# The last 55 scatter columns of a graph sort moved beside the norm, the weight products and the projection that follow it

**Trace summary.** One profiled execution on the slowest core, in us unless ns is written; L12 is line 12 of the kernel. 1 busy time (PEld: TensorE's weight loads), 2 busy tenths in 40 slices (PEclk: granted clock), 3 DMA queues, 4 the chain that ended last, 5 costly groups with the idle time before them and its releaser, 6 DMA issues. The chain is left out here.

```text
span 8544.1 us, 114189 instructions
## 1 busy us (share of the span) xinstructions
PE 5992.5 (70%) x20290; PEld 3702.7 (43%) x20291; DVE 3966.5 (46%) x11102; ACT 1286.7 (15%) x3711; POOL 4509.9 (53%) x4694
## 2 busy tenths in 40 slices
PE   4723887878845826664558767867677677677798
PEld 4722333333324714433447653336344344344576
DVE  6572445454451045667761015554444445445333
ACT  2201000000001211220012220002101001001333
POOL 1774776767727524766746116740674674673000
PEclk9999656555557968876777886559777777777899
DMA  0001334343335722332321433320332332332000
GB/s 29 2 2 53 104 105 105 105 104 104 104 79 186 239 60 87 104 85 83 104 70 29 146 116 104 104 70 0 112 105 58 113 105 57 115 105 55 14 15 22
DMA packets 427361, 718.08 MB, mean 84 GB/s; under 512 B 131403, under 2 KB 277918, under 8 KB 427230
## 3 DMA queue, kind: packets, MB, share of 16 engines
q0 software_dynamic: 211936, 512.30, 22.0%
q1 hardware_dynamic: 215294, 204.22, 7.7%
HBM read 643.62 MB, written 72.57 MB: 84 GB/s over the span
## 5 line engine op out<-in xcount | busy, mean ns | idle before, releaser
L882 PE MATMUL bank<-ag_rows,ag_hot 128*128 128x256 f32 x5824 | 2830.4, 600 | 898.6 <-DVE ag_hot L929 310.7
L882 PEld LDWEIGHTS bank<-ag_rows,ag_hot 128*128 128x128 f32 x5824 | 1274.6, 267 | 2414.2 <-issue 1054.3
L806 POOL DMA_INDIRECT ag_rows<-sage_table,ag_idx x1248 | 1183.9, 949 | 947.6 <-ACT ag_idx L791 583.4
L806 POOL DMA_INDIRECT ag_rows<-gcn_table,ag_idx x1248 | 1186.2, 951 | 524.9 <-issue 369.9
L939 DVE TENSOR_TENSOR ACC<-ACC,bank 128x256 f32 x1456 | 608.9, 418 | 1432.9 <-PE bank L882 1244.9
L939 DVE TENSOR_TENSOR ODD<-ODD,bank 128x256 f32 x1456 | 607.4, 417 | 442.3 <-PE bank L882 439.5
L200 POOL DMA_INDIRECT rec_dram_dst<-out_rec,slot x391 | 424.9, 1087 | 279.8 <-DVE slot L405 160.9
L806 POOL DMA_INDIRECT es_rows<-k_table,es_idx x416 | 394.5, 948 | 336.3 <-ACT es_idx L791 216.6
L929 DVE TENSOR_SCALAR ag_hot<-iota,rec_dst 128x128 f32<-128x128 f32 x2496 | 527.9, 300 | 37.0 <-issue 36.5
L806 POOL DMA_INDIRECT at_rows<-v_table,at_idx x416 | 394.8, 949 | 199.5 <-issue 120.0
L806 POOL DMA_INDIRECT ag_rows<-w_table,ag_idx x416 | 394.9, 949 | 192.4 <-issue 124.6
(11 more groups left out here) (433 smaller groups left out, 7817.8 us busy)
## 6 DMA issues: line engine op xcount, KB each, us to landing
rt_w<-in_L_ffn_w SPq DMA_DIRECT2D x132, 512.0 KB
rt_w<-in_L_ffn_Wd SPq DMA_DIRECT2D x36, 1024.0 KB
ag_rows<-gcn_table,ag_idx POOLq DMA_INDIRECT x1248
ag_rows<-sage_table,ag_idx POOLq DMA_INDIRECT x1248
rt_x<-L_sent SPq DMA_DIRECT2D x102, 128.0 KB
L_returned<-rt_out SPq DMA_DIRECT2D x102, 128.0 KB
sage_table<-T SPq DMA_DIRECT2D x3, 3200.0 KB
L_sent<-zeros SPq DMA_DIRECT2D x1, 8448.0 KB
```

The costliest lines, as they stand in the source:

```text
L806: nc.gpsimd.indirect_dma_start(rows[:, j * stride:j * stride + D], None, table[:, :], bass.IndirectOffsetOnAxis(ap=idx_ring[:, j:j + 1], a ...
L882: nc.tensor.matmul(c.bank[j % banks][:, 0:D], hot[:, q * P:(q + 1) * P], rows[:, q * D:(q + 1) * D], start=True, stop=True).then_inc(s["pr ...
```

**Starting point.**

| what | value |
|---|---|
| time, median of 3 runs (lowest to highest) | 8571.36 us (8548.83 to 8573.58) |
| profiled execution: time, span | 8545.85 us, 8544.1 us |
| busy over the span: PE, DVE, POOL | 70%, 46%, 53% |
| scatters of the first sort: count, first and last start | 391, 168.2 and 711.1 us |
| last VectorE instruction of the first sort starts | 620.98 us |
| gathers from the GCN table: count, mean of one | 1248, 951 ns |
| 900 to 1000 us (first aggregation): PE busy, granted clock, gathers | 81.68 us, 0.65, 81 |

**Computes.**

```python
def gcn_layer(x, src, dst, deg_inv_sqrt, W, b):
    h = x @ W
    norm = deg_inv_sqrt[src] * deg_inv_sqrt[dst]
    msg = h[src] * norm[:, None]
    out = jax.ops.segment_sum(msg, dst, num_segments=N_NODES)
    return out + b
...
x = x + _L0_gnn_ref(_layernorm(x, axis=-1), edge_index, W1, b1, W2, b2, W3, b3)   # three gcn_layer in a row
...                                                                               # seven more layers
```

**Patch.** The sort scatters only columns 0 to 335 in its own block. Columns 336 to 351 (16) are scattered beside the norm, 352 to 363 (12) beside the weight products, and 364 to 390 (27) beside the projection. Each of those blocks now has GpSimd work, and waits for the landing of its share. The fetch of the records moves to the end of SyncE's program in `project`, behind the stores of the table. Also, the two DMAs of the key list count on a semaphore `wc` of their own, so `digits(0)` waits for the keys alone, and `records(0)` waits for the other two lists.

```diff
 EARLY = 240
+SORTED = 42 * CB
+NORMED = SORTED + 16
+WEIGHED = NORMED + 12
...
                     for dst, src in zip(held, order.sources):
-                        sp.dma_start(dst[0:P - 1, 0:ES], src[0:full].rearrange("(p t) -> p t", p=P - 1)).then_inc(read.sem, 16)
-                        sp.dma_start(dst[P - 1:P, 0:E - full], src[full:E].rearrange("(p t) -> p t", p=1)).then_inc(read.sem, 16)
+                        sig = s["wc"] if b == 0 and dst is held[0] else read
+                        sp.dma_start(dst[0:P - 1, 0:ES], src[0:full].rearrange("(p t) -> p t", p=P - 1)).then_inc(sig.sem, 16)
+                        sp.dma_start(dst[P - 1:P, 0:E - full], src[full:E].rearrange("(p t) -> p t", p=1)).then_inc(sig.sem, 16)
...
                 sp.wait_ge(s["stored"].sem, s["stored"].at(32))
-                fetch(c, sp, both[0])
...
-                scatter(c, pool, both[0], 0, ES, s["slot_out"])
-                pool.sem_inc(s["scattered"].sem, 1)
+                scatter(c, pool, both[0], 0, SORTED, s["slot_out"])
...
                 def digits(b):
-                    v.wait_ge(lists_read[b].sem, lists_read[b].at(96))
+                    if b == 0:
+                        v.wait_ge(s["wc"].sem, s["wc"].at(32))
+                    else:
+                        v.wait_ge(lists_read[b].sem, lists_read[b].at(96))
...
                 def records(b):
+                    if b == 0:
+                        v.wait_ge(lists_read[b].sem, lists_read[b].at(64))
...
-def layernorm(c, turn=False, eps=1e-5):
+def layernorm(c, turn=False, eps=1e-5, beside=None):
+            if beside is not None:
+                @block.gpsimd
+                def _(pool):
+                    beside(pool)
...
-def project(c, ins, outs, post_steps=0, loads=(), spread_bias=False):
+def project(c, ins, outs, post_steps=0, loads=(), spread_bias=False, sorting=None):
+            if sorting is not None:
+                @block.gpsimd
+                def _(pool):
+                    scatter(c, pool, sorting, WEIGHED, ES)
+                    pool.sem_inc(s["scattered"].sem, 1)
...
                         sp.wait_ge(c.written[b].sem, c.written[b].at(16 * len(stores) * ((G + 1 - b) // 2)))
+                if sorting is not None:
+                    fetch(c, sp, sorting)
...
-def gcn(c, a):
-    layernorm(c)
+def gcn(c, a, order):
+    layernorm(c, beside=lambda pool: scatter(c, pool, order, SORTED, NORMED))
+    scatter_passed(c, SORTED, NORMED)
...
-        gcn_weights(c, a, w_all, biases)
+        gcn_weights(c, a, w_all, biases, lambda pool: scatter(c, pool, order, NORMED, WEIGHED))
+        scatter_passed(c, NORMED, WEIGHED)
...
-        project(c, [scaled], [([w_all], None, ("both", lambda g: c.rows(c.ACC, g, D, AW), table))])
+        project(c, [scaled], [([w_all], None, ("both", lambda g: c.rows(c.ACC, g, D, AW), table))], sorting=order)
```

More of the change, by code:

```diff
@@ L500, in sort_edges @@
     s["wa"].passed(96)
-    s["wb"].passed(96)
+    s["wb"].passed(64)
+    s["wc"].passed(32)
     s["loaded"].passed(32)
@@ L505, in sort_edges @@
     s["gates_ready"].passed(12)
-    scatter_passed(c, 0, ES)
-    for n in ("scattered", "slot_ready", "row_sums", "stats_ready", "act", "cleared"):
+    scatter_passed(c, 0, SORTED)
+    for n in ("slot_ready", "row_sums", "stats_ready", "act", "cleared"):
         s[n].passed(1)
-    s["fetched"].passed(16)
     s["rows_ready"].passed(BINS)
@@ L749, in project @@
         s["const_ready"].passed(1)
+    if sorting is not None:
+        scatter_passed(c, WEIGHED, ES)
+        s["scattered"].passed(1)
+        s["fetched"].passed(16)
     s["rows_ready"].passed(nin * G)
@@ L971, in as_k, with gcn_weights @@
     return t.rearrange("p (k f) -> p k f", k=KD)
-def gcn_weights(c, a, w_all, biases):
+def gcn_weights(c, a, w_all, biases, beside):
     nc, s = c.nc, c.s
@@ L2801, in build @@
             with ExitStack() as first:
-                sort_edges(c, a["x"], [Order(c, "dst", a["dst"], a["src"], a["edge_weight"], c.scratch(first)), by_source])
-            gcn(c, a)
+                by_target = Order(c, "dst", a["dst"], a["src"], a["edge_weight"], c.scratch(first))
+                sort_edges(c, a["x"], [by_target, by_source])
+                gcn(c, a, by_target)
             moe_relu(c, a, by_source)
```

**Predicted.** GpSimd's scatter was taken to pace the sort, with VectorE done at 621 us. The sum -77.5 (norm earlier, fetch included) + 5 + 11.4 + 4 - 17 = -74 us gave 8495 us, range 8470 to 8518.

**Effect.** Run time went down by 0.84%.

The changed kernel took 8498.11 us in the median of 4 runs (8486.12 to 8504.33), the kernel before 8572.47 us (4 runs, 8548.83 to 8575.42). The ratio is 0.9916, with a 95% interval from 0.9898 to 0.9934: about 74 us less, inside the range of 8470 to 8518 us and close to the 8495 us that was forecast.

A forecast was written before the change was run, and what follows sets the result against it.

The forecast's parts named there:

- keys earlier: At the front, the keys should be there at about 14.9 us instead of 32.2, starting the sort some 17 us earlier.
- 55 columns out of the sort: In the sort, 55 columns at about 1.26 us less: its last scatter starts 69.3 us earlier, at 641.8 us.
- end of the sort to the norm, with the fetch gone: Last scatter to norm: 0.95 us for itself and 1.7 until landed, so the norm starts at about 644.4 us.
- norm longer: Norm took 16.9 us; its 16 columns need 20.2 + 1.7 us, so it grows by 5.
- weight products: Weight products took 21.3 us and hide their 12 columns (16.8 us).
- projection longer, with the fetch at its end: Projection took 32.5 us; 27 columns need 34.0 + 1.7, the fetch about 8.2, so it grows by 11.4 us.
- scatters slowed beside VectorE: Moved scatters slowed by VectorE working beside them: 4 us added.
- The scatter sets the pace of the sort, and VectorE ends sooner: From 168 to 712 us GpSimd's scatter sets the pace; VectorE is through with the sort at 621 us.
- The 8.2 us from its issue to the norm: The fetch, moved behind the projection's columns, was taken to need about 8.2 us there.
- The forecast's strongest rival: In the aggregation, TensorE's granted clock falls from 0.65 to 0.50, adding 95 us, about 8592 us; slower was given 0.03.
- the later stages only shift: Stages after the projection should only shift, since GpSimd's gathers pace the aggregation.

The follow-up runs named there:

- the move alone: Changed kernel without the key list's own semaphore, so only the 55 columns and the fetch are moved: 8522.12 us against 8578.91 us before, ratio 0.9932.

**Why the prediction was right.**

**The main cause is that 55 columns of scatter, in which GpSimd worked alone, now run while VectorE, TensorE and ScalarE work on the norm, the weight products and the projection.** With the columns and the fetch moved, keys as before, the kernel went from 8578.91 to 8522.12 us (0.9932) and the first aggregation from 792.59 to 733.03 us. That the overlap does it, and not the earlier end of the sort, a run with all 55 columns beside the projection shows: there GpSimd's scatters and the fetch were alone again for 45 us, and the aggregation started at 746.35 us instead of 717.23. Nor is it the fetch's new place: with the fetch behind the projection and all columns still in the sort, the aggregation started at 779.13 us, against 774.51 with the keys' semaphore alone.

**The second cause is the keys' own semaphore.** By itself it took the kernel from 8578.91 to 8562.52 us (0.9983). VectorE's first digit instruction moved from 32.21 to 16.11 us and the last scatter from 711.06 to 694.99 us, the same 16 us.

The forecast was a sum, in which 55 columns and the fetch leave the sort, the three blocks behind it grow and the keys come earlier. This is what each step measured, from the traces before and after up to the first aggregation:

| term | forecast, us | measured, us |
|---|---|---|
| keys earlier | -17 | -16.1 |
| 55 columns out of the sort | -69.3 | -69.4, and 1.5 back by a slower row of scatters |
| end of the sort to the norm, with the fetch gone | -8.2 | -4.8 (10.89 to 6.14) |
| norm longer | +5 | +6.7 |
| weight products | 0 | -1.9 |
| projection longer, with the fetch at its end | +11.4 | +8.6 |
| scatters slowed beside VectorE | +4 | about 0.3, contained in the three blocks above |
| sum | -74 | -75.4 |

The mechanism held, and that the sum came out so close is partly luck. The first four steps gave 7.4 us less than the forecast has, and the last three 8.7 us more, so that only 1.3 us are left.

- "The scatter sets the pace of the sort, and VectorE ends sooner" held: the last columns of the sort and the moved ones kept a pitch of 1.26 us, and the norm still waited 27.66 us behind VectorE's last work in the sort.
- The fetch was mis-sized, twice and with opposite signs. The 8.2 us from its issue to the norm were read as its own length, won ahead of the norm and paid again behind the projection. Behind the projection, issue to use took 4.85 us (712.38 to 717.23), and the distance from the last scatter to the norm shrank by 4.8 us. With the fetch moved alone the norm started no sooner after the last scatter (11.04 against 10.90 us with the keys' semaphore alone), so even those 4.8 us came together with the move of the columns and not from the fetch alone; why is open.
- The weight products lost 1.9 us, nearly all of it because their second eight 128x256 matmuls took 1.99 us instead of 3.78. With all 55 columns beside the projection, and so no scatter beside the weight products, these matmuls took 1.99 us too, and the weight products 18.8 us, against 19.3 in the changed kernel and 21.3 before; so it isn't the work of the moved columns. The granted clock reads 1.00 at the slow and the quick eight alike, so it doesn't explain them, and the cause is open.
- The 4 us for slowed scatters were not there: the pitch was 1.267, 1.262 and 1.270 us beside the norm, the weight products and the projection, against 1.263 alone. 55 columns times some 0.005 us are 0.3.
- The forecast's strongest rival was that TensorE, with less rest ahead of the aggregation, is granted 0.50 of its clock instead of 0.65 there and holds the gathers up by 95 us. The lower clock came in part and cost nothing. From 825 to 925 us the granted clock was 0.56 (between the two levels, 1.00 for 2.4 GHz and 0.50 for 1.2), with TensorE busy for 89.51 us; before, in the same stretch of the first aggregation, 0.65 and 81.68. But gathers numbered 80 in 100 us against 81, and the time from the first to the last gather of the three aggregations was 1626.6 us against 1628.5: GpSimd's gathers set the pace, as the forecast said. With the fetch moved alone, and no column, it was 1634.0 us, so these differences don't follow the moved columns.

The view of that stretch after the change (columns as in the views of windows: busy PE, PEld, DVE, ACT, POOL, then granted clock, DMA share, GB/s):

```profile
825.00:925.00 100.00, 89.51 (x162) 38.27 (x160) 47.01 (x160) 4.17 (x20) 75.79 (x80) 0.56 0.37 105
```

The second eight matmuls of the weight products, before, after the change, and with all 55 columns beside the projection:

```profile
752.18 3.78 PE L1008 MATMUL bank<-gw,gw_t 128*128 128x256 f32 x8 [0.85 <-DVE gw L1033]
670.59 1.99 PE L1036 MATMUL bank<-gw,gw_t 128*128 128x256 f32 x8 [0.85 <-DVE gw L1061]
663.91 1.99 PE L1032 MATMUL bank<-gw,gw_t 128*128 128x256 f32 x8 [0.85 <-DVE gw L1057]
```

The gain of 75 us at the first aggregation is still there at the end: the medians differ by 74.4 us, and with the move alone the two numbers are 59.6 and 56.8 us. The two traces by themselves don't show it: there the lead falls from 77.3 us at the last gather of the three aggregations to 59.7 us at the end. That the later stages only shift rests on the medians.

**What to carry to other kernels.**

Work of an engine that stands alone ahead of a block can be cut into pieces that fit beside the next blocks; what is won is the time in which another engine works beside it, so size each piece to its block: here 16, 12 and 27 columns lengthened three blocks by 13 us in all, where 55 in one block lengthened it by 44, the fetch behind them included in both. A wait on a shared semaphore that covers more than the next instruction needs is worth a semaphore of its own where the chain behind it reaches the end. Read a DMA's cost from its landing, not from the next instruction behind it: a change of block may hide in the same gap.

**What was not expected of the hardware.**

**A list of 200 KB took some 8 us** (an estimate: its size at the 25 GB/s below). In the changed kernel the keys were used 9.4 us after their second issue ended (6.69 to 16.10 us), and while the lists were moving the windows of before show little traffic; the columns are window, length, busy time of PE, PEld, DVE, ACT and POOL, granted clock, DMA share, GB/s:

```profile
9.00:17.00 8.00, 0.00 (x0) 0.00 (x0) 0.00 (x0) 0.00 (x0) 0.00 (x0) 1.00 0.07 25
17.00:25.00 8.00, 0.00 (x0) 0.00 (x0) 0.00 (x0) 0.00 (x0) 0.00 (x0) 1.00 0.07 26
```

That is 25 GB/s at a share of 0.07 of the 16 DMA engines, which is about one engine. The Trainium skill ("DMA: Bandwidth & Descriptors", section "Why a DMA increments its semaphore by 16 and not by 1") says that a transfer over 127 partitions is put on a single engine; the lists are loaded over 127 partitions, and this trace agrees. A load over 128 partitions wasn't tried.

**One VectorE instruction held a scatter for nearly its whole length.** In the timeline of the changed kernel, still within the sort:

```profile
509.06 10.83 DVE L490 TENSOR_TENSOR ACC<-hi,iota 128x10192 bf16<-128x10192 f32 x1
509.08 0.96 POOL L203 DMA_INDIRECT rec_dram_dst<-out_rec,slot  x1 [0.30 <-issue]
510.35 10.37 POOL L203 DMA_INDIRECT rec_dram_dst<-out_rec,slot  x1 [0.30 <-issue]
```

A scatter that takes 0.96 us elsewhere took 10.37 us and ended 0.8 us behind the instruction. The Trainium skill ("SBUF — State Buffer", section "Who interferes with whom") says that a VectorE instruction with two inputs in SBUF contends with a GpSimd instruction that reads SBUF. The held scatter, which takes its slots from SBUF, agrees with it, but the scatter that began 0.02 us after the same instruction took 0.96 us, and no run here tests the reason. The kernel before shows the same pair, 0.95 and then 10.38 us beside 10.83. The moved columns met no such long instruction: beside the statistics of the norm, which have one input, they kept 0.96 us.

**The change from the sort to the norm costs several microseconds in which nothing is recorded**, and it isn't constant: from the start of the last scatter, which itself takes 0.96 us, to the norm 6.13 and 6.14 us passed in three runs with 336 columns in the sort, and 11.04 us with 391 and no fetch. The cause stays open.
